# The stores of a two-layer recalibration kernel issued from ScalarE's queue instead of SyncE's

**Profile.** The page is one execution under the profiler, slowest core; times in us unless marked ns, Lnnn a source line. Parts: engine busy times, 40 slices in busy tenths (PEclk is TensorE's granted clock), DMA queues, the critical chain, the costliest instruction groups (busy, mean ns, idle before and its releaser), DMA issues.

```text
span 1408.4 us, 24692 instructions
## 1 busy us (share of the span) xinstructions
PE 1399.7 (99%) x6150; PEld 1153.4 (82%) x6150; DVE 1222.0 (87%) x1418; ACT 1061.9 (75%) x1546; POOL 529.2 (38%) x999
## 2 busy tenths in 40 slices
PE   8999999999999999999999999999999999999998
PEld 5888888888888888888888888888888888888887
DVE  7888898888888888889888888898888988888885
ACT  6777777777777777777777777777777777777777
POOL 2633424334244243342433434424334244343330
PEclk9999999999999999999999999999999999999999
DMA  9999999999999999999999999999999999999996
GB/s 374 424 426 420 406 414 405 414 406 404 412 405 414 410 404 413 409 410 412 406 413 409 408 415 407 407 411 407 417 407 404 417 406 416 410 404 413 408 410 253
DMA packets 84971, 571.41 MB, mean 406 GB/s; under 512 B 9568, under 2 KB 9824, under 8 KB 20064
## 3 DMA queue, kind: packets, MB, share of 16 engines
q1 hardware_dynamic: 84816, 571.26, 99.9%
q10 hardware_dynamic: 144, 0.03, 0.0%
HBM read 302.81 MB, written 268.44 MB: 406 GB/s over the span
## 4 chain that ended last, share of the span: by engine, by line
PE 97%; DVE 1%; DMA 1%; ACT 0%; issue 0%; SPq 0%; ACTq 0%
PE h_psum L375 16%; PE h_psum L376 16%; PE h_psum L377 16%; PE y_psum L441 16%; PE y_psum L442 16%; PE y_psum L440 16%; DMA x_raw<-x 1%; DVE x_lo L298 0%; ACT y_out L491 0%; DVE x_hi L303 0%; DVE x_lo L292 0%; DVE h_lo L310 0%; SPq L175 0%; DVE w_lo L251 0%; ACT h_raw L479 0%
## 5 line engine op out<-in xcount | busy, mean ns | idle before, releaser
L491 ACT ACTIVATE y_out<-y_psum,norm_now 128x512 f32<-128x512 f32 x1024 | 712.5, 788 | 0.6 <-PE y_psum L426 0.6
L298 DVE TENSOR_TENSOR x_lo<-x_raw,x_hi 128x1024 fp32r<-128x1024 f32 x508 | 622.6, 1225 | 17.5
L477 ACT ACTIVATE h_hi<-h_psum,norm_now 128x512 fp32r<-128x512 f32 x256 | 199.8, 780 | 334.9 <-PE h_psum L377 329.5
L441 PE MATMUL y_psum<-h_lo,w_hi 128*128 128x512 f32 x1020 | 396.7, 389 | 0.0
L442 PE MATMUL y_psum<-h_hi,w_lo 128*128 128x512 f32 x1020 | 396.7, 389 | 0.0
L440 PE MATMUL y_psum<-h_hi,w_hi 128*128 128x512 f32 x1020 | 396.7, 389 | 0.0
L375 PE MATMUL h_psum<-x_hi,w_hi 128*128 128x512 f32 x1016 | 395.4, 389 | 0.6 <-DVE w_lo L251 0.6
L376 PE MATMUL h_psum<-x_lo,w_hi 128*128 128x512 f32 x1016 | 395.3, 389 | 0.0
L377 PE MATMUL h_psum<-x_hi,w_lo 128*128 128x512 f32 x1016 | 395.2, 389 | 0.0
L303 DVE CAST x_hi<-x_raw 128x1024 fp32r<-128x1024 f32 x507 | 348.2, 687 | 0.0
L219 POOL TENSOR_TENSOR norm_now<-par_now,rinv 128x5 f32<-128x5 f32 x62 | 36.9, 596 | 737.4 <-ACT y_out L491 737.4
(11 more groups left out here) (61 smaller groups left out, 392.6 us busy)
## 6 DMA issues: line engine op xcount, KB each, us to landing
out<-y_out SPq DMA_DIRECT2D x254, 1024.0 KB, 8.8
x_raw<-x SPq DMA_DIRECT2D x253, 1024.0 KB, 10.5
w_raw<-weights SPq DMA_DIRECT2D x63, 512.0 KB, 10.9
x_raw<-x SPq DMA_DIRECT2D x4, 512.0 KB, 9.3
out<-y_out SPq DMA_DIRECT2D x7, 256.0 KB, 2.7
lead_raw<-lead SPq DMA_DIRECT2D x4, 320.0 KB, 4.6
par<-params SPq DMA_DIRECT2D x1, 775.0 KB, 10.6
w_raw<-weights SPq DMA_DIRECT2D x1, 256.0 KB, 9.0
```

What stands on the lines that cost most here:

```text
L298: dve.tensor_tensor(x_lo[:, slot, cols], x_raw[:, slot, cols], x_hi[:, slot, cols].bitcast(F32), ALU.subtract).then_inc(x_split, 1)
L441: pe.matmul(acc, wh, hl[:, cols], start=False, stop=False)
L477: act.activation(h_hi[:, slot, :], h_psum[:, slot, :], ACT_FN.Relu, **norm(0, w_slot)).then_inc(h_done, 1)
L491: act.activation(y_out[:, slot, chunk(j)][:, cols], y_bank(j, n)[:, cols], ACT_FN.Sigmoid, **norm(1 + j, w_slot)).then_inc(y_done, 1)
```

**Starting point.**

| what | value |
|---|---|
| time, median of 3 runs | 1409.48 us (1409.43 to 1409.58) |
| the profiled execution's own time | 1410.2 us |
| its span | 1408.4 us |
| TensorE clock granted | 0.999 of full speed |
| TensorE (PE) busy | 1399.7 us, 99% |
| VectorE (DVE) busy | 1222.0 us, 87% |
| ScalarE (ACT) busy | 1061.9 us, 75% |
| GpSimd (POOL) busy | 529.2 us, 38% |
| DMA | 571.41 MB, mean 406 GB/s, its one large queue 99.9% of 16 engines' span |
| chain that ended last | PE 97%, DVE 1%, DMA 1% |

**Computes.**

```python
def _L0_rec_ref(x, W1, b1, g1, be1, m1, v1, W2, b2, g2, be2, m2, v2):
    h = jnp.einsum('bdc,cid->bci', x, W1) + b1[None]
    h = (h - m1[None]) * (g1[None] * jax.lax.rsqrt(v1 + EPS)[None]) + be1[None]
    h = jax.nn.relu(h)
    y = jnp.einsum('bci,cdi->bcd', h, W2) + b2[None]
    y = (y - m2[None]) * (g2[None] * jax.lax.rsqrt(v2 + EPS)[None]) + be2[None]
    w = jax.nn.sigmoid(jnp.transpose(y, (0, 2, 1)))
    return w
```

**Change tried.** SyncE's loop loses the stores and keeps the loads. `finish_y` on ScalarE waits for its own sigmoids' semaphore and issues the unit's store itself, on ScalarE's own queue; in the last two units it issues a piece after each sigmoid.

```diff
--- before.py
+++ after.py
@@ -157,20 +157,6 @@
                             sp.wait_ge(w_split, CH_PER_BODY * g + slot)
                         load_weights(CH_PER_BODY * g + slot + W_SLOTS, slot)
 
-                    unit, slot = U_BODY * g + k, k % X_SLOTS
-                    if last and k >= U_BODY - 2:
-
-                        for n in range(J + (k == U_BODY - 1)):
-                            cols = chunk(n)
-                            if k == U_BODY - 1 and n >= J - 1:
-                                cols = slice((J + n - 1) * NB // 2, (J + n) * NB // 2)
-                            sp.wait_ge(y_done, J * unit + n + 1)
-                            sp.dma_start(out[unit, :, cols], y_out[:, slot, cols])\
-                                .then_inc(out_stored[slot], DMA)
-                    else:
-                        sp.wait_ge(y_done, J * (unit + 1))
-                        sp.dma_start(out[unit, :, :], y_out[:, slot, :]).then_inc(out_stored[slot], DMA)
-
             for j in range(J):
                 sp.dma_start(lead_raw[:, j, :], lead[j, :, :]).then_inc(lead_loaded[j], DMA)
             for n in range(HALVES):
@@ -479,7 +465,7 @@
                 act.activation(h_raw[:, slot, :], h_psum[:, slot, :], ACT_FN.Relu,
                                **norm(0, w_slot)).then_inc(h_done, 1)
 
-            def finish_y(unit, k, stored, final):
+            def finish_y(unit, k, stored, final, pieces):
                 slot, w_slot = k % X_SLOTS, k // Q % W_SLOTS
                 if stored is not None:
                     act.wait_ge(out_stored[slot], stored)
@@ -490,6 +476,14 @@
                         act.wait_ge(layer2_done, J * unit + j + n + 1)
                         act.activation(y_out[:, slot, chunk(j)][:, cols], y_bank(j, n)[:, cols], ACT_FN.Sigmoid,
                                        **norm(1 + j, w_slot)).then_inc(y_done, 1)
+                        if pieces:
+                            piece = slice(j * NB + n * NB // parts, j * NB + (n + 1) * NB // parts)
+                            act.wait_ge(y_done, J * unit + j + n + 1)
+                            act.dma_start(out[unit, :, piece], y_out[:, slot, piece])\
+                                .then_inc(out_stored[slot], DMA)
+                if not pieces:
+                    act.wait_ge(y_done, J * (unit + 1))
+                    act.dma_start(out[unit, :, :], y_out[:, slot, :]).then_inc(out_stored[slot], DMA)
 
             def body(g, first=False, last=False):
                 for k in range(U_BODY):
@@ -501,7 +495,7 @@
                     finish_y(U_BODY * g + k, k,
                              None if first and k < X_SLOTS else
                              DMA * (U_BODY // X_SLOTS * g + k // X_SLOTS),
-                             last and k == U_BODY - 1)
+                             last and k == U_BODY - 1, last and k >= U_BODY - 2)
 
             act.dma_start(par[:, 0:W_SLOTS, :, :], params[:, 0:W_SLOTS, :, :]).then_inc(par_first, DMA)
             one = nc.const_aps.tensor(1.0, (P, 1), F32)
```

**Outcome.** New time over old: 1.0025, so close to no change.

The changed kernel takes 1412.97 us (median of 11 runs, 1412.51 to 1413.71) against 1409.60 us (median of 11 runs, 1409.20 to 1409.79): 3.4 us more, a ratio of 1.0025 with a 95% interval of 1.0017 to 1.0032. The profiled execution has a span of 1411.9 us at a granted clock of 0.999. It is the slowest of the 11 runs (1413.71 us); the profiled execution of the kernel before, with its 1410.2 us, also lies 0.6 us above its median, so the two traces differ by 3.5 us where the medians differ by 3.4.

A forecast was written before the change was run, and what follows sets the result against it. TensorE was taken to bound the kernel, busy 1399.7 of 1408.4 us. The sum was 1409.5 + 0 (steady stretch) + 4 (gaps between the last sigmoids) = 1413.5 us, 8 times in 10 between 1411.9 and 1416.0 us.

The forecast's parts named there:

- The steady stretch: Units before the end: a store issue of 0.35 us plus 0.2 to 0.3 us address arithmetic fits ScalarE's 1.32 us wait; 0 added.
- Loads start up to one unit earlier and earn nothing: SyncE's queue: loads no longer wait behind sigmoids (975.9 us), but TensorE waits for no load, so 0 gained.
- 0.5 us for each of 8 gaps: Last two units on ScalarE: each sigmoid ends, its store issues and the stream resumes before the next; 4 us in all.
- Nothing follows that could absorb it: End of the kernel: no later work hides the 4 us of gaps between the last sigmoids, so all of it counts.
- The way to no slower: Last sigmoids: the next starts during the store issue, each gap costs only 0.1 us drain, 1410.4 us; within 0.2%: chance 0.15.
- the rival on the slow side: Every unit: two competing queues hold ScalarE's issue beyond 1.32 us; 0.05 us each would give 1426 us; no separate chance.

**Why the prediction was right, and what it missed.**

Forecast were 1413.5 us in a range of 1411.9 to 1416.0 us; measured were 1412.97 us. The time grew by 3.4 us, where 4.0 were expected. The place and the mechanism were right; that the size came so close is in part luck, as two misses of the sum offset each other (below).

**The main cause.** The growth comes from the last two units alone. There ScalarE runs nine sigmoids in a row with nothing else left to do, and the change puts a small store behind each: wait for that sigmoid's end, issue, then the next sigmoid. The pitch rose from 0.66 to 1.20 us and the nine took 9.97 us instead of 5.70. With these nine stores alone moved to ScalarE and all 254 whole ones left on SyncE the kernel took 1412.97 us, the whole growth; with the nine back on SyncE and the 254 on ScalarE it took 1409.78 us, against 1409.58 of the kernel before.

**The steady stretch, expected at 0: right.** ScalarE had 1.32 us of waiting for TensorE in each unit, and the issue of a whole store was expected to fit into it. It did and left 0.82 us in the unit shown, and nowhere in the steady stretch less than 0.7; 0.15 us pass ahead of it, where 0.2 to 0.3 had been taken for address arithmetic. The units stay 5.44 us apart in the mean. The idle time in front of the Relu is printed as 1.31 us, as if nothing had been added, since an issue is not counted as work. One has to look at the issue's own row to see how much of the gap is taken.

**Loads start up to one unit earlier and earn nothing: nothing earned, right; the lead was small.** SyncE's queue no longer stands behind the sigmoids, where it had waited for 975.9 us, but the loads then wait for VectorE to free their slot, for 1166.8 us instead of 27.3. They are issued 0.59 us earlier at the median and at most 0.85, of a unit of 5.44 us. The median load also lands in 8.2 instead of 10.5 us. TensorE's busy time is 1400.5 of 1411.9 us: it waited for no load before and could gain none. The Trainium skill, "DMA: Bandwidth & Descriptors", section "Issuing engines are not separate DMA queues", says that transfers started by several engines run on the same 16 DMA engines and interleave. The trace agrees: the two queues share the busy time at 54.4% and 45.2%, and the mean rate is 405 GB/s after 406.

**0.5 us for each of 8 gaps: right in mechanism, a little small.** The growth of 4.27 us over 8 gaps is 0.53 us each, 0.27 us more in all than forecast. The prediction took 2.78 us for four sigmoids as a pitch of 0.69 us; the last one's tail has to come off first, and (2.78 - 0.78) / 3 is 0.67. So the overlap that is lost in each gap is 0.12 us and not 0.10. The rest of a gap is 0.03 us from the sigmoid's end to the issue, 0.34 of issue and 0.05 until the next start.

**"Nothing follows that could absorb it": wrong, and by this the sum came out 0.6 us too high.** The end of the last sigmoid was followed by a landing that was not a constant. Before, the small stores came every 0.66 us and kept DMA busy without a break, so that the last ones stood in a queue and landed 2.9 us after their issue. Spread to 1.20 us, DMA runs empty between them, and the last ones land in 1.9 us. The prediction took 2.7 us for both kernels, a median over the seven larger stores, most of which were in that queue. With the stores on ScalarE's queue but 0.66 us apart the last ones took 2.9 us again, so it is the distance that shortens the landing and not the queue. The landing gave back about 1.0 us, the gaps cost 0.27 more than forecast: 4.27 minus 1.0 makes 3.3 us, and 3.4 were measured.

**The way to no slower, a sigmoid that starts while the store is being issued: it exists on the chip, but not in this order of instructions.** Where the queue waits for the end of sigmoid n and then issues its store, sigmoid n+1 stands behind both, and nothing can run beside the issue. With each small store moved behind the next sigmoid, its wait is nearly over when the queue comes to it, the issue lies within that sigmoid, the pitch is 0.66 us again, and the kernel took 1410.31 us: 2.7 of the 3.4 us come back on the same queue. That the prediction had 1410.4 us for this rival is chance: it reckoned a drain of 0.1 us in each of 8 gaps (which adds up to 1410.3), while seven gaps cost nothing and the one between the two units costs about 0.6, as there a store is issued right behind its own sigmoid. So the cost is not ScalarE's issue of 0.34 us as such; it is the wait on its own last result placed in front of the next piece of work, which leaves the engine empty through the issue and the restart.

**Loads and stores that compete from two queues and hold back ScalarE's issues, the rival on the slow side: not seen to cost.** No issue on ScalarE took over 0.37 us in the changed kernel. VectorE did wait for a load near 40 us, 2.6 us in the trace of the changed kernel and 0.6 to 1.7 us in two others with whole stores on ScalarE from the start, but the units kept their distance in those two, and with the small stores of the end back on SyncE the time was 1409.78 us, and with the first 8 whole stores given back as well 1409.67.

**What to carry to other kernels.**

A store can be issued from the engine that made its data at no cost while that engine waits for another one in each round; measure the gap in the steady stretch, and then look at the first and last rounds on their own, for there the gap may be missing. If an engine must issue its own stores, put each behind the next instruction of compute instead of straight behind its own, so that the wait on its result is over and the issue runs beside the work. When the end of a kernel is stretched, take the last landing from how full the queue will be then, and not from the median of the busy one. And when a queue is freed of one wait, ask which wait comes next before you count on an earlier start.

**What the runs showed of the hardware that was not expected.**

A DMA issue of 0.34 us on ScalarE's queue ran beside a sigmoid in the engine, and the sigmoids kept a pitch of 0.66 us with an issue in each gap. Behind a wait on the sigmoid just started, the same issue took 0.53 us of pitch.

The same bytes at the same mean rate (405 to 406 GB/s) landed sooner when loads and stores came from two queues: with whole stores on ScalarE's queue a load of 1 MB took 8.1 to 8.2 us to land and a store 8.3 to 8.4; with both on SyncE's queue it was 10.5 to 10.7 and 8.8 to 8.9. The loads are issued at other moments too, so whether the second queue or the moment does it is not shown. At the start, where DMA moves some 425 GB/s, the balance was the other way: in the stretch from 15 to 75 us the median load took 13.7 to 14.8 us in the three traces with whole stores on ScalarE from the start and 11.0 to 11.7 in the two with them on SyncE; the store took 9.0 to 9.2 us instead of 10.0 to 10.5.

GpSimd's busy time rose from 529 to 565 us. It was 529 again with only the nine small stores on ScalarE, and 565 to 567 in each kernel with whole stores there. GpSimd is not on the chain that ended last; the cause stays open.
